# Attention output tiles started in the last head, and a post-norm tail with its statistics and scaling moved

**Profile.** One profiled execution on the slowest core, in us unless ns is written; L12 is line 12 of the kernel. 1 busy time (PEld: TensorE's weight loads), 2 busy tenths in 40 slices (PEclk: granted clock), 3 DMA queues, 4 the chain that ended last, 5 costly groups with the idle time before them and its releaser, 6 DMA issues.

```text
span 4199.9 us, 65144 instructions; the slowest of 8 cores (4168.9 to 4199.9 us)
## 1 busy us (share of the span) xinstructions
PE 3937.9 (94%) x21568; PEld 2086.4 (50%) x21568; DVE 3210.6 (76%) x2404; ACT 2383.5 (57%) x2294; POOL 186.5 (4%) x184
## 2 busy tenths in 40 slices
PE   5999999999999989999999999999879899999995
PEld 3334444444444434444444444434368778787883
DVE  3768999999999989999999999989911644525546
ACT  2657888888888878788887878878800000000000
POOL 0000000000000010000000000000000000000000
PEclk8979999999999999999999999999989999999997
DMA  8753454544545393554645555465685774666544
GB/s 139 155 108 87 107 117 92 119 107 103 106 109 111 88 181 81 139 126 116 141 120 134 126 134 135 109 143 114 168 274 194 223 251 159 212 220 200 204 159 157
DMA packets 528575, 605.88 MB, mean 144 GB/s; under 512 B 457536, under 2 KB 457536, under 8 KB 482688
## 3 DMA queue, kind: packets, MB, share of 16 engines
q1 hardware_dynamic: 465856, 376.51, 32.4%
q0 software_dynamic: 25920, 188.76, 20.3%
q10 hardware_dynamic: 36480, 36.45, 3.2%
HBM read 506.76 MB, written 117.96 MB: 149 GB/s over the span
## 4 chain that ended last, share of the span: by engine, by line
PE 73%; DMA 9%; DVE 8%; issue 4%; ACT 3%; SPq 1%; ACTq 0%; DVEq 0%; POOL 0%; POOLq 0%
PE PA L500 18%; PE PA L567 16%; PE PA L522 9%; PE PA L523 9%; PE PA L537 8%; PE PA L536 8%; DVE acc L753 3%; PE PA L552 3%; DMA sum_s<-rcp 2%; ACT E L692 2%; PE PA L583 2%; DMA scol<-sum_s 2%; DMA xsT<-xsb 2%; DMA woT<-woT_s 1%; DVE bn L791 1%
## 5 line engine op out<-in xcount | busy, mean ns | idle before, releaser
L692 ACT ACTIVATE E<-PA,konst 128x1024 bf16<-128x1024 f32 x2048 | 2252.6, 1113 | 597.9 <-PE PA L523 455.4
L753 DVE TENSOR_TENSOR acc<-acc,E 128x2048 f32<-128x2048 f32 x896 | 2052.9, 2291 | 174.9 <-ACT E L692 113.2
L500 PE MATMUL PA<-xT,wqT 128*128 128x512 bf16 x4096 | 1210.7, 385 | 6.4 <-ACT rcp L643 3.9
L567 PE MATMUL PA<-woT,ctxT 128*128 128x256 bf16 x8192 | 913.8, 275 | 49.1 <-DMA woT<-woT_s 30.5
L567 PEld LDWEIGHTS PA<-woT,ctxT 128*128 128x128 bf16 x8192 | 806.3, 99 | 159.4 <-issue 53.5
L522 PE MATMUL PA<-qT,K 128*128 128x512 bf16 x2048 | 785.7, 384 | 63.3 <-ACT E L692 58.8
L536 PE MATMUL PA<-E,V 128*128 128x512 bf16 x2048 | 785.7, 384 | 2.8 <-ACT cxf L635 2.1
L523 PE MATMUL PA<-qT,K 128*128 128x512 bf16 x2048 | 786.4, 384 | 0.0
L537 PE MATMUL PA<-E,V 128*128 128x512 bf16 x2048 | 786.2, 384 | 0.0
L500 PEld LDWEIGHTS PA<-xT,wqT 128*128 128x128 bf16 x4096 | 394.8, 99 | 585.3 <-issue 162.0
L785 DVE TENSOR_TENSOR z<-PA,z 128x256 f32<-128x256 f32 x256 | 104.8, 417 | 580.6 <-PE PA L567 580.5
(11 more groups left out here) (39 smaller groups left out, 1201.0 us busy)
## 6 DMA issues: line engine op xcount, KB each, us to landing
woT<-woT_s SPq DMA_DIRECT2D x144, 1024.0 KB, 7.1
stg<-wq_in POOLq DMA_DIRECT2D x32, 1024.0 KB, 11.7
wqT_s<-wqT SPq DMA_DIRECT2D x32, 1024.0 KB, 4.6
rcp<-inv_s ACTq DMA_DIRECT2D x64, 512.0 KB, 3.7
wqT<-wqT_s SPq DMA_DIRECT2D x32, 1024.0 KB, 6.4
stg<-wo_in POOLq DMA_DIRECT2D x32, 1024.0 KB, 8.2
woT_s<-wor SPq DMA_DIRECT2D x32, 1024.0 KB, 8.6
z<-x_in POOLq DMA_DIRECT2D x16, 2048.0 KB, 12.8
```

The lines of the kernel that those rows point to most:

```text
L500: mm = e.matmul(bank(b), m.wqT[n % 2][:, c * 128:(c + 1) * 128], m.xT[:, c * HT + tt * 512:c * HT + tt * 512 + 512], start=(c == 0), stop= ...
L567: mm = e.matmul(bank(w % 4, 256), m.ctxT[row % 5][:, c * 128:(c + 1) * 128], wo[:, c, :, :], start=(c == 0), stop=(c == NH - 1))
L692: e.activation(m.E[u % 14], PA[:, b:b + 1024], AF.Exp, m.konst[:, 0:1], SCALE).then_inc(m.a_e, 1)
L753: e.tensor_add(m.acc2, m.acc2, E).then_inc(m.v_acc, 1)
```

**Starting point.**

- time, median of 3 runs: 4215.86 us (4212.24 to 4829.07)
- time of the profiled execution: 4201.46 us
- its span, slowest core (core 4): 4199.9 us
- spans of the 8 cores: 4168.9 to 4199.9 us
- PE busy (share of the span): 3937.9 us (94%)
- DVE busy: 3210.6 us (76%)
- ACT busy: 2383.5 us (57%)
- L692 exponential, ACT, 128x1024, x2048: mean 1113 ns
- L753 sum of a pair of chunks, DVE, 128x2048, x896: mean 2291 ns
- L791 statistics, DVE, 128x512, x256: 156.5 us, mean 679 ns
- L804 scaling of a row, DVE, 128x4096, x32: 77.2 us, mean 2413 ns
- L812, L815 folding adds, DVE, 128x1024, x48: mean 1226 ns
- last output tile's matmuls begin (L567): 4139.5 us
- granted TensorE clock, 3000 to 3040 us, 3040 to 3080, 3080 to 3120, 3120 to 3320: 0.96, 0.75, 0.86, 1.00
- granted TensorE clock, 4120 to 4200 us: 0.72

**Task.**

```python
def _L0_attn_ref(hidden_states, k_cache, v_cache, Wq, Wo, block_table):
    q = (hidden_states @ Wq.T)...                      # then rotary embedding
    K, V = k_cache[block_table], v_cache[block_table]  # 8 kv heads for 32 heads
    attn = softmax(q K^T / sqrt(128)); ctx = attn V
    return ctx @ Wo.T

def _L0_ffn_ref(x, kernel):                            # 512 x 4096 int8, repeated 8 times
    w = broadcast(kernel, (8, 512 * 4096)).reshape(4096, 4096)
    return x @ w                                       # = (x folded to 512 columns) @ kernel

x = _layernorm(x + _L0_attn_ref(x, ...))
x = _layernorm(x + _L0_ffn_ref(x, L0_ffn_kernel))
```

**Patch.**

- While the last head's final 28 chunks run, TensorE also makes output tiles 0 and 1, in banks 6 and 7. The loads for them are issued earlier in SyncE's program. The last head's sums are taken after tile 4, its inversion on VectorE after tile 7, its normalization after tile 12.
- Statistics of the first layer norm are taken per 512 columns, as soon as the two tiles of those columns are added.
- A row is folded unscaled. The scale and the shift by eight times the mean are applied to the folded 512 columns (konst[:, 2:4] holds -1 and -8).
- Both scalings of the full row go to ScalarE (one activation each, behind the fold's transposition), except the last row's second one, which VectorE does in two halves, each with a store of its own on SyncE's queue.
- The second feed-forward half of the last two rows goes to banks 0 to 3.

```diff
 START = (0, 0, 2, 4, 16, 18, 22, 24, 32, 34, 38, 40, 48, 50, 54, 56)
 NPOS = START[-1] + NOB
 TILES = [(q, row) for q in range(NPOS) for row in range(NROW) if START[row] <= q < START[row] + NOB]
+EARLY = 2
+
+
+def _early(u):
+
+    first = UNITS - 28
+    if u < first:
+        return 0
+    return min(64, 2 * (u - first + 1) + max(0, u - first - 15))
+
+
+def _tile_bank(w):
+    return 6 + w if w < EARLY else w % 4
+
+
 LAST = [TILES.index((START[row] + NOB - 1, row)) for row in range(NROW)]
 PASSED = [0]
 for _q in range(NPOS):
...
         STAGES.setdefault(_at + _d, []).append((_name, _row))
 NTILE = max(STAGES) + 1
+APART = [row for _w in sorted(STAGES) if _w >= len(TILES) for _name, row in STAGES[_w]
+         if _name == "ffn1"]
+
 MOMENTS = {}
 for _w in range(NTILE):
     for _name, _row in STAGES.get(_w, ()):
...
         if hd == 30:
             x_block(12)
             x_block(13)
+        if hd == 62:
+            wo_store(29)
+            wo_block(30)
+            wo_load(0)
+            cx_load(0)
+            cx_load(1)
         if hd:
             cx_store(hd - 1)
         if hd == 2:
...
             k_block(8)
         elif hd % 4 == 1 and hd // 4 + 1 < NSTEP and hd != 29:
             k_block(hd // 4 + 1)
-        if hd >= 32:
+        if hd >= 32 and hd != 62:
             if hd > 32:
                 wo_store(hd - 33)
             wo_block(hd - 32)
         if hd == 62:
-            wo_load(0)
             wo_load(1)
-            for row in range(4):
-                cx_load(row)
+            cx_load(2)
+            cx_load(3)
     wo_store(31)
     wo_load(2)
     wo_load(3)
-    cx_store(63)
-    cx_load(4)
     for q in range(2, NPOS):
         if q + 2 < NPOS:
             wo_load(q + 2)
+        if q == 6:
+            cx_store(63)
+            cx_load(4)
         for row in range(NROW - 5):
             if START[row] + NOB == q + 1:
                 cx_load(row + 5)
+    for half in range(2):
+        o, row = half * 2048, NROW - 1
+        e.wait_ge(m.v_y, half + 1)
+        e.dma_start(out=m.y_out[row * 128:(row + 1) * 128, o:o + 2048],
+                    in_=m.z[row % 6][:, o:o + 2048]).then_inc(m.d_yl, 16)
+    e.wait_ge(m.d_yl, 32)
 def gpsimd_program(e, m):
...
         e.dma_start(out=m.fw[c], in_=m.fk_in[c * 128:(c + 1) * 128, :]).then_inc(m.d_fk, 16)
     def y_store(row):
-        e.wait_ge(m.v_y, row + 1)
+        e.wait_ge(m.a_y, row + 1)
         e.dma_start(out=m.y_out[row * 128:(row + 1) * 128, :], in_=m.z[row % 6]
                     ).then_inc(m.d_y[row % 6], 16)
...
         e.wait_ge(m.p_w, 8 * row - 8)
         x_load(row)
-    for row in range(NROW):
+    for row in range(NROW - 1):
         y_store(row)
         if row + 6 < NROW:
             e.wait_ge(m.d_y[row % 6], 16 * (row // 6 + 1))
             x_load(row + 6)
     for k in range(6):
-        e.wait_ge(m.d_y[k], 16 * ((NROW + 5 - k) // 6))
+        e.wait_ge(m.d_y[k], 16 * ((NROW + 4 - k) // 6))
 def tensor_program(e, m):
...
             e.wait_ge(m.v_ro, in_bank[b] + 1)
         if sums_in[b]:
             e.wait_ge(m.a_sr, sums_in[b])
+        if hd == 63:
+            e.wait_ge(m.v_w, EARLY)
         sums += 1
         sums_in[b] = sums
         o = half * 512
         e.matmul(bank(b)[0:1, :], m.ones[:, 0:1], m.acc[:, o:o + 512], start=True, stop=True
                  ).then_inc(m.p_sum, 1)
+    def out_mm(k):
+
+        w, c = divmod(k, NH)
+        q, row = TILES[w]
+        b = _tile_bank(w)
+        if c == 0:
+            if w == EARLY:
+                e.wait_ge(m.a_e, UNITS)
+            if w == PASSED[q]:
+                e.wait_ge(m.d_wb[q % 2], 32 * (q // 2 + 1))
+            if q == START[row]:
+                e.wait_ge(m.d_ct[row % 5], 16 * (row // 5 + 1))
+            if w < EARLY:
+                e.wait_ge(m.v_ro, in_bank[b] + 1)
+                if sums_in[b]:
+                    e.wait_ge(m.a_sr, sums_in[b])
+            elif w >= EARLY + 4:
+                e.wait_ge(m.v_w, w - 3)
+        wo = m.woT[q % 2].rearrange("p (h c o) -> p c h o", h=2, o=128)
+        mm = e.matmul(bank(b, 256), m.ctxT[row % 5][:, c * 128:(c + 1) * 128],
+                      wo[:, c, :, :], start=(c == 0), stop=(c == NH - 1))
+        if c == NH - 1:
+            mm.then_inc(m.p_w, 1)
+
     def out_tile(w):
-        q, row = TILES[w]
-        if w == 0:
-            e.wait_ge(m.a_e, UNITS)
-        if w == PASSED[q]:
-            e.wait_ge(m.d_wb[q % 2], 32 * (q // 2 + 1))
-        if q == START[row]:
-            e.wait_ge(m.d_ct[row % 5], 16 * (row // 5 + 1))
-        if w >= 4:
-            e.wait_ge(m.v_w, w - 3)
-        wo = m.woT[q % 2].rearrange("p (h c o) -> p c h o", h=2, o=128)
-        for c in range(NH):
-            mm = e.matmul(bank(w % 4, 256), m.ctxT[row % 5][:, c * 128:(c + 1) * 128],
-                          wo[:, c, :, :], start=(c == 0), stop=(c == NH - 1))
-        mm.then_inc(m.p_w, 1)
+        for k in range(w * NH, (w + 1) * NH):
+            out_mm(k)
     def ffn(row, half):
         if half == 0:
...
                 e.wait_ge(m.d_fk, 64)
                 e.wait_ge(m.a_cx, 64)
                 e.wait_ge(m.a_sr, 128)
-        if row or half:
+        b = 4
+        if half and row in APART:
+            b = 0
+            e.wait_ge(m.v_w, len(TILES))
+            if row - 1 in APART:
+                e.wait_ge(m.v_f, 2 * row)
+        elif half == 0 and row - 1 in APART:
+            e.wait_ge(m.v_f, 2 * row - 1)
+        elif row or half:
             e.wait_ge(m.v_f, 2 * row + half)
         for ic in range(4):
             for nn in range(4):
                 o = half * 2048 + nn * 512
-                mm = e.matmul(bank(4 + nn), m.xsT[:, ic * 128:(ic + 1) * 128],
+                mm = e.matmul(bank(b + nn), m.xsT[:, ic * 128:(ic + 1) * 128],
                               m.fw[ic][:, o:o + 512], start=(ic == 0), stop=(ic == 3))
         mm.then_inc(m.p_f, 1)
...
             head_sums(hd - 1, j // 11)
         for k in range(_proj(u - 1), _proj(u)):
             project(k)
+        for k in range(_early(u - 1), _early(u)):
+            out_mm(k)
     context(UNITS - 1)
-    head_sums(63, 0)
-    head_sums(63, 1)
-
-    for w in range(NTILE):
+
+    for w in range(EARLY, NTILE):
         if w < len(TILES):
             out_tile(w)
+        if w == 4:
+            head_sums(63, 0)
+            head_sums(63, 1)
         for name, row in STAGES.get(w, ()):
             if name == "ffn0":
                 ffn(row, 0)
...
         e.dma_start(out=m.xsT.rearrange("p (c t) -> p c t", t=128), in_=m.xsb, transpose=True
                     ).then_inc(m.d_xs, 16)
+    def scale_row(row, sem):
+
+        mv, z = m.mv[row % 4], m.z[row % 6]
+        e.activation(z, z, AF.Identity, mv[:, 4:5], mv[:, 3:4]).then_inc(sem, 1)
+
     def deviation(k, row):
-        mv = m.mv[row % 2]
+        mv = m.mv[row % 4]
         e.wait_ge(m.v_mv, k)
         e.activation(mv[:, 2:3], mv[:, 1:2], AF.Sqrt, m.konst[:, 1:2], 1.0).then_inc(m.a_std, 1)
...
     row_in(63)
     inverse_out(63)
     inverse_in(63)
-    for (name, row), k in MOMENTS.items():
-        deviation(k, row)
-        if name == "first":
-            xs_transpose(row)
+    for w in range(NTILE):
+        for name, row in STAGES.get(w, ()):
+            if name in ("first", "add1"):
+                deviation(MOMENTS[name, row], row)
+            elif name == "fold":
+                xs_transpose(row)
+                scale_row(row, m.a_z)
+            elif name == "second" and row < NROW - 1:
+                e.wait_ge(m.v_sc, row + 1)
+                scale_row(row, m.a_y)
 def vector_program(e, m):
...
         return steps
     def out_tile(w):
+
         q, row = TILES[w]
+        b = _tile_bank(w)
         z = m.z[row % 6][:, q % NOB * 256:(q % NOB + 1) * 256]
         e.wait_ge(m.p_w, w + 1)
         if q == START[row]:
             e.wait_ge(m.d_z[row % 6], 16 * (row // 6 + 1))
-        e.tensor_add(z, PA[:, (w % 4) * 512:(w % 4) * 512 + 256], z).then_inc(m.v_w, 1)
+        e.tensor_add(z, PA[:, b * 512:b * 512 + 256], z).then_inc(m.v_w, 1)
+        if q % 2:
+            e.wait_ge(m.v_w, w + 1)
+            c = q % NOB // 2
+            moments(row, c, c + 1)
     def moments(row, c0, c1):
-        z, bn = m.z[row % 6], m.bn[row % 2]
+        z, bn = m.z[row % 6], m.bn[row % 6]
         for c in range(c0, c1):
             e.bn_stats(bn[:, 6 * c:6 * c + 6], z[:, c * 512:(c + 1) * 512]).then_inc(m.v_l, 1)
             step()
     def together(row):
         e.wait_ge(m.v_l, steps)
-        e.bn_aggr(m.mv[row % 2][:, 0:2], m.bn[row % 2][:, :]).then_inc(m.v_mv, 1)
-
-    def scale_row(row, name, sem):
-
-        mv, z = m.mv[row % 2], m.z[row % 6]
+        if row >= 4:
+            e.wait_ge(m.a_y, row - 3)
+        e.bn_aggr(m.mv[row % 4][:, 0:2], m.bn[row % 6][:, :]).then_inc(m.v_mv, 1)
+
+    def scales(row, name, sem):
+
+        mv = m.mv[row % 4]
         e.wait_ge(m.a_std, MOMENTS[name, row])
```

(64 more changed lines are left out.)

**Effect.** The kernel now needs 1.1% less time.

| | before | changed |
|---|---|---|
| time, median | 4216.49 us (4 runs) | 4173.23 us (4 runs, 4151.51 to 4613.56) |
| ratio to before | | 0.9892, 95% interval 0.9851 to 0.9933 |
| profiled execution, its span | 4201.46, 4199.9 us | 4173.60, 4172.0 us |
| spans of the 8 cores | 4168.9 to 4199.9 us | 4088.7 to 4172.0 us |

The kernel is 1.1% faster, about 43 us. Medians and highest times include executions in which one die ran at a lower clock, and the ratios leave those out.

A forecast was written before the change was run, and what follows sets the result against it. The prediction took three places on the path that sets the end as the bound: front 14 us, middle 17 and end 15. Their sum, 46 us off 4215.86, gave about 4170 us, range 4145 to 4196.

The forecast's parts named there:

- The front, forecast at 14 us: Head of second stage: VectorE wait removed, two tiles done in last head; next load out 10 to 18 us earlier, 14 us.
- VectorE's wait of 18.6 us: Head of second stage: TensorE stands 18.6 us because VectorE waits for the last inverse before adding a tile; change removes it.
- the third pair of Wo: Front: SyncE issues it only at 3059.51 us, behind Wo's last transposition; tile 4 needs it, so gain is not full.
- stalls in the last head for tile 0's loads: Last head: late loads stall TensorE, sums' chain holds VectorE and TensorE some 50 us longer; 4265 us with nothing gained behind.
- The middle, forecast at 17 us: Middle: TensorE waits 39.4 us in 11 pieces for folded rows; folds leaving sooner save 17 us.
- fear that ScalarE's scaling of an earlier row would stand ahead of the transposition: Middle: an earlier row's scaling on ScalarE, some 4 us, can stand ahead of the transposition.
- How much sooner the fold leaves: Middle: fold leaves the last tile 5.4 us (eight statistics of 679 ns) and 2.4 us of scaling sooner.
- VectorE's relief gives nothing in the middle: Middle: VectorE's work that moves to ScalarE gives nothing, as TensorE is busy there.
- The end, forecast at 15 us: End: statistics (4.79 us) and scalings (2.43 us) leave the chain, last rows' halves overlap, last store splits in two; 15 us.
- The waits for Wo stay or grow: TensorE's 30.5 us of waits for Wo stay or grow, since a faster TensorE meets the same loads.

**Why the prediction came out right, and where its steps did not.**

The main cause of the outcome is that a row's post-norm work on VectorE became shorter between its last output tile and the transposition of its fold, and shorter again at the kernel's end. With this part alone (no output tile in the last head) the kernel took 4154.36 us, ratio 0.9832 (0.9773 to 0.9891); with the early tiles alone the ratio was 1.0024 (0.9975 to 1.0072), no difference. The whole change took 4173.23 us, ratio 0.9892 (0.9851 to 0.9933).

The prediction said 4170 us within 4145 to 4196, as the sum of three terms, 14 us at the front (from the last heads to the first output tiles), 17 in the middle (first feed-forward matmul to last output tile) and 15 at the end. The total was met, and partly by luck. In the mean of the cores the three gave 6.1, 31.2 and 21.4 us in the profiled executions, and 3.0 more ahead of the first feed-forward matmul: 61.7 us, not 46. The time fell by only 43 us because the slowest core lies further above the mean of the cores with the change (36.1 us, against 18.2 before and 16.6 with the post-norm part alone). In the profiled execution that core entered the last heads 26.3 us later than the slowest one before, with the same program up to there. The prediction has no term for that.

- **The front, forecast at 14 us.** It was right that VectorE's wait of 18.6 us would go and that the third pair of Wo, issued behind the last transposition of Wo, would still hold output tile 4: a wait of 25.4 us for Wo took its place. From the last exponential to tile 4 it is 19.3 us less in the mean of the cores, and the last head, with two tiles more in it, is 6.9 us shorter. But the head before it (head 62, counted from 0) grew from 41.0 to 58.3 us, so that the front gave 6.1 us of the mean and nothing that the time shows. The step that failed is the estimate that loads can be issued earlier at no price. The prediction had the danger only as stalls in the last head for tile 0's loads; it struck a head sooner and by another way. ScalarE waits in program order for the round trip of the sums of the head before, and the trip's load of 4 KB, beside the second transposition of Wo and the early loads, landed after 36.2 us on core 0 (on core 2 the reciprocal that waits for it started 36.8 us after its issue) and after some 12 us on the others. With the transposition alone moved back, head 62 took 52.1 us, with no core over 53.6: the early loads cost all cores 11 us, the transposition two cores some 25 us each. Moving it back gained nothing in the mean, as the head and the tiles behind took 8.3 us longer.
- **The middle, forecast at 17 us.** The mechanism was right: TensorE waited for folded rows. The term was too small: the middle fell by 31.2 us in the mean of the cores (844.7 to 813.5). The forecast took 17 of the 39.4 us of such waits from 3040 us on. Of these only 25.0 lie in the middle and the rest at the end, but in the middle nearly all went: 26.6 to 2.3 us in the mean of the cores. The saving was held down for fear that ScalarE's scaling of an earlier row would stand ahead of the transposition. With the scaling back on VectorE the transposition went out at the same 10 us behind the last tile and the middle was 816.8 us, so that this fear had no cost behind it. What the forecast left out is the clock: matmuls at half speed fell from 30.2 to 13.8 us in the mean, which gives about 8 us on top of the waits.
- **How much sooner the fold leaves.** The forecast added the eight statistics (5.4 us) and the scaling (2.4 us) up to 7.8 us. The transposition of a lightly loaded row went out 5.2 us sooner (15.2 to 10.0 us behind its last tile), since VectorE's program puts the adds of two later tiles ahead of the fold's last instructions and the second of these is ready only 7.1 us after the row's last tile. For the same reason the two pieces don't add: statistics taken early but the scaled row folded gave 16.0 us and a middle of 850.9, the unscaled fold with late statistics 12.6 us and 836.1.
- **VectorE's relief gives nothing in the middle.** Right: the same 816.8 us with VectorE doing the scalings, against 813.5, within the scatter of the cores.
- **The end, forecast at 15 us.** It was 21.4 us (61.7 to 40.3). The parts named were right. The statistics behind the last tile were priced at 4.79 us and gave 5.0 (45.3 us with them put back, post-norm part alone, against 40.3). The scalings were priced at 2.43 us; with both back on VectorE the end is 49.7 us, 9.4 more, of which two scalings are on the chain and 4.8 us are a transposition that lands in 7.3 instead of 2.5 us beside the store of a result. How much the store in two halves and the other banks of the last two rows give by themselves was not run.
- **The waits for Wo stay or grow.** They stay: 25.7 and 22.1 us in the middle in the mean of the cores. On the slowest core they come to 30.5 and 56.4 us, and the growth is the one wait of 25.4 us at tile 4, not a faster TensorE that meets the same loads.

**What to carry to other kernels.**

Look at what must be done between the last input of a row and the next engine's start, and take out of it what can be done before (statistics by column block) or after (scaling of what the next engine doesn't read); who does the moved work matters little while that engine is idle enough. Look too at where the work stands in its engine's program: time that is freed ahead of a fixed wait stays unused until other work is put there. Test the pieces together as well: here two pieces gave 27.7 us together, and 8.6 and nothing alone. Before moving loads earlier, look up what small, latency-bound transfer shares their stretch and which engine waits for it in program order. And judge such a change by stage and on all cores: here the start of head 61 alone, with the same program up to there, differed by 23 to 60 us between the cores of an execution, as much as any term of the change gives.

**What was not expected of the hardware.**

A DMA transposition is not of one price. From head 61 on those of Wo's blocks held SyncE's queue for 4.7 to 6.4 us in the changed kernel; the second one in head 62 of the changed kernel held it for 8.0 to 9.0 us on six cores, and for 32.82 and 31.8 us on cores 0 and 2. On core 0, between 2955 and 2995 us, SyncE's queue had 81.3% of the time of the 16 DMA engines and moved 1.66 MB:

```profile
q1 hardware_dynamic: 4033, 1.66, 81.3%
q0 software_dynamic: 155, 2.11, 37.2%
q10 hardware_dynamic: 146, 0.01, 0.2%
...
wor<-stg SPq DMA_TRANSPOSE x1, 46.5
```

A row load of 2 MB on GpSimd's queue ran beside it (2.11 MB in this stretch). But it runs on every core: it starts 7.3 to 9.1 us behind the issue of the second transposition on the six, and 6.8 and 6.7 us behind it on these two. Whether so little decides is not shown; with the scalings on VectorE a core at 6.9 us took 54.2 us for head 62 and one at 7.2 us took 69.7. Why it strikes some cores stays open; with the transposition one position later it struck none (4.7 to 4.9 us).
